# Third layer's self attention in a four-layer decoder: the three turns of the loop over pairs of batches, as a loop or written out

**Profiler page.** One profiled execution on the slowest core, in us unless ns is written; L12 is line 12 of the kernel. 1 busy time (PEld: TensorE's weight loads), 2 busy tenths in 40 slices (PEclk: granted clock), 3 DMA queues, 4 the chain that ended last, 5 costly groups with the idle time before them and its releaser, 6 DMA issues. The chain is left out here.

```text
span 2309.7 us, 40574 instructions
## 1 busy us (share of the span) xinstructions
PE 1926.5 (83%) x12996; PEld 1312.7 (57%) x12996; DVE 1491.2 (65%) x3988; ACT 1008.5 (44%) x2613; POOL 954.9 (41%) x1428
## 2 busy tenths in 40 slices
PE   5998569999668943899999897797997999999955
PEld 2554347888566522575666554574664565656544
DVE  5774757777588978667557675875764455554650
ACT  2664445555343322446365456221443545454512
POOL 3550235666341300545445452332664243342534
PEclk8999669999889975899999998898998999999968
DMA  1000611111130000000000000000000000000042
GB/s 41 2 1 33 268 46 16 21 20 20 30 141 1 1 1 0 1 1 0 0 0 1 1 1 1 1 1 2 1 2 6 1 1 0 0 0 0 0 139 79
DMA packets 34647, 50.92 MB, mean 22 GB/s; under 512 B 3289, under 2 KB 29017, under 8 KB 33856
## 3 DMA queue, kind: packets, MB, share of 16 engines
q1 hardware_dynamic: 26352, 40.73, 5.1%
q0 software_dynamic: 8144, 8.27, 2.1%
HBM read 39.00 MB, written 10.06 MB: 21 GB/s over the span
## 5 line engine op out<-in xcount | busy, mean ns | idle before, releaser
L3253 ACT ACTIVATE l3x_lane_p<-l3x_lane_s,l3x_lane_nmax 128x192 f32<-128x192 f32 (+1 forms) x256 | 119.1, 473 | 111.5 <-DVE l3x_lane_nmax L3311 111.5
L3100 POOL TENSOR_TENSOR l3x_lane_pc<-l3x_lane_p,l3x_lane_rec 128x128 f32<-128x128 f32 x128 | 51.3, 401 | 245.5 <-DVE l3x_lane_rec L3318 244.3
L337 POOL TENSOR_TENSOR l2a_lane_p<-l2a_lane_p,l2a_lane_weight 128x512 f32<-128x512 f32 (+1 forms) x128 | 106.0, 828 | 108.1 <-DVE l2a_lane_weight L673 105.0
L573 ACT ACTIVATE l2a_lane_p<-l2a_lane_r,l2a_lane_nmax 128x128 f32<-128x128 f32 (+1 forms) x256 | 106.0, 429 | 43.2 <-DVE l2a_lane_nmax L661 43.2
L435 PE MATMUL l2a_lane_r<-l2a_lane_kbd,l2a_lane_q 128*128 128x256 f32 (+1 forms) x256 | 107.5, 505 | 0.0
L3101 POOL TENSOR_TENSOR l3x_lane_p<-l3x_lane_p,l3x_lane_rec 128x512 f32<-128x512 f32 (+1 forms) x128 | 106.0, 828 | 0.0
L3311 DVE TENSOR_REDUCE l3x_lane_nmax<-l3x_lane_s 128x2 f32<-128x640 f32 (+1 forms) x128 | 87.8, 687 | 24.1 <-PE l3x_lane_s L3164 23.5
L1153 DVE TENSOR_REDUCE l0a_nmax<-l0a_first 128x2 f32<-128x512 f32 x128 | 82.4, 686 | 31.3 <-PE l0a_first L943 29.2
L3160 PE MATMUL l3x_lane_s<-l3x_lane_k,l3x_lane_q 64*128 64x320 f32 (+1 forms) x512 | 89.9, 428 | 10.4 <-ACT l3x_lane_p L3253 8.5
L393 PE MATMUL l2a_lane_r<-l2a_lane_xnT,L_attn_weights 128*128 128x256 f32 x384 | 91.8, 394 | 0.0
L1089 ACT ACTIVATE l0a_pt<-l0a_second 128x512 f32<-128x512 f32 x128 | 69.6, 595 | 46.2 <-PE l0a_second L963 46.1
(11 more groups left out here) (803 smaller groups left out, 5698.5 us busy)
## 6 DMA issues: line engine op xcount, KB each, us to landing
L_ffn_weights<-L_ffn SPq DMA_DIRECT2D x1, 13435.0 KB, 36.0
l3f_w<-L_ffn_W SPq DMA_DIRECT2D x16, 256.0 KB, 6.2
L_attn_weights<-L_attn SPq DMA_DIRECT2D x1, 2449.0 KB, 10.3
L_xattn_weights<-L_xattn SPq DMA_DIRECT2D x1, 2114.0 KB, 19.4
L_ffn_weights<-L_ffn SPq DMA_DIRECT2D x16, 128.0 KB, 3.7
l0f_rows<-l0f_act SPq DMA_DIRECT2D x1, 1056.0 KB, 5.4
l0f_rowv<-L_ffn SPq DMA_DIRECT2D x1, 1024.0 KB, 4.6
l0f_acc<-sb_x SPq DMA_DIRECT2D x1, 1024.0 KB, 5.2
```

The costliest lines, as they stand in the source:

```text
L337: pool.tensor_tensor(P[:, :, 0:n], P[:, :, 0:n], by[:, i % self.PR, :].unsqueeze(2).to_broadcast([128, 2, n]), ALU.mult).then_inc(self.p_d ...
L573: e = act.activation(self.P[m][:, hh, 0:n], R.bank(k)[:, hh * S:hh * S + n], ACT.Exp, bias=self.nmax[:, m, hh:hh + 1], accum_out=self.sums ...
L3253: e = act.activation(self.P[m][:, hh, :, :].rearrange("p t k -> p (t k)")[:, 0:n], self.scores[:, hh * 512:hh * 512 + n], ACT.Exp, bias=se ...
```

**Starting point.**

| | us |
|---|---|
| time, median of three runs | 2320.44 |
| time of the profiled execution | 2311.48 |
| span of the profiled execution | 2309.7 |
| TensorE busy (matmuls) | 1926.5 |
| VectorE busy | 1491.2 |
| ScalarE busy | 1008.5 |
| GpSimd busy | 954.9 |
| mean granted TensorE clock, as a share of full speed | 0.909 |

**Reference program.**

```python
def _L2_attn_ref(hidden_states, Wq, Wk, Wv, Wo, Wkc, Wg_slc, Wg_swa):
    NH, NKV, D = 16, 4, 64
    g_slc = jax.nn.sigmoid(hidden_states @ Wg_slc.T)
    g_swa = jax.nn.sigmoid(hidden_states @ Wg_swa.T)
    q = (hidden_states @ Wq.T).reshape(B, S, NH, D)
    k = (hidden_states @ Wk.T).reshape(B, S, NKV, D)
    v = (hidden_states @ Wv.T).reshape(B, S, NKV, D)
    ...
    q = q * cos + _rotate_half(q) * sin
    k = k * cos + _rotate_half(k) * sin
    k, v = jnp.repeat(k, 4, axis=2), jnp.repeat(v, 4, axis=2)
    ...
    scores = jnp.einsum('bqhd,bkhd->bhqk', q, k) * scale
    scores = jnp.where(cmask[None, None], scores, -jnp.inf)      # causal
    p = jax.nn.softmax(scores, axis=-1)
    out = jnp.einsum('bhqk,bkhd->bqhd', p, v) * (g_slc + g_swa)[..., None]
    return out.reshape(B, S, NH * D) @ Wo.T
# in the decoder: x = x + _L2_attn_ref(_layernorm(x), ...)
```

**Modification.** One line of `batches`, which writes the instruction stream of each of the four compute engines of this stage: the loop over i on the engine becomes a loop in the program that writes the instructions. Each engine then has the instructions of turns 0, 1 and 2 one behind the other, in the order in which it ran them before, with i a constant in every one of them.

```diff
@@ -700,7 +700,7 @@
         yield from beside(items(eng, i, NI, steps), start(eng, i + 1))
 
     in_turn(*(start(eng, 0) for start, items, steps in parts))
-    with eng.Fori(0, last) as i:
+    for i in range(last):
         in_turn(*(round_of(*part, i) for part in parts))
     in_turn(*(items(eng, last, 0, steps) for start, items, steps in parts))
```

**After the run.** About level: a run takes 0.42% less time than it did.

| | before | after | ratio of after to before, 95% interval |
|---|---|---|---|
| first timing, 6 runs each | 2320.64 us | 2309.97 us | 0.9958, 0.9938 to 0.9977 |
| second timing, 23 and 12 runs | 2319.55 us | 2315.42 us | 0.9979, 0.9955 to 1.0003 |

The kernel is faster by 10.7 us in the first timing and by 4.1 us in the second, where the interval takes in no change at all. The twelve runs of the second timing lie in two groups, in the order in which they are listed: the first six took 2300.6 to 2313.8 us (median 2307.9), the last six 2317.0 to 2323.0 us (median 2320.9). The kernel before has no such step (2320.1 us in its first twelve runs, 2317.6 us in the other eleven), so the 4.1 us stand between two values and not near either.

The account below looks back on a forecast made before the run. The prediction took the stage to be bound by the chain through TensorE. From 2320.4 us it took 2.8 us for register arithmetic and jumps and 2.1 us for the clock: about 2316 us, range 2308 to 2323 us.

Parts of the forecast that it names:

- Register waits: Register arithmetic ahead of waits in the turns: 0.3 us a turn in scores, as much in projections, 1.8 us in three turns.
- The jump: At loop edges VectorE idles 0.55 us before its first maximum, against 0.21 us behind the loop: 1 us saved in all.
- The clock: Score stretches of turns 1 and 2, 2.0 and 2.3 us slower at loop edges: at even chances worth 4.3 / 2 = 2.1 us.
- Fetching the longer code: Engines fetch two more turns of instructions; priced at nothing, since turn 0 was fetched fresh and ran at 46.7 us.
- The rival with its slower time: Dips stay, shifted timing brings three more of 2.3 us, here or in later stages: 2324.5 us; slower by over 0.2%: 0.12.

**Why the prediction was right in its direction, and which of its terms were off.**

**The main cause.** The change makes the stage 3.0 us shorter, 371.2 to 368.2 us where TensorE's clock was low equally long, and with the other eleven parts of the decoder left out the median falls by 2.9 us, from 398.6 to 395.7 us. At a granted clock of 0.976 to 0.977 these short kernels took 398.6 and 396.2 us, 2.4 us apart. What is saved is mostly the register arithmetic ahead of waits and addresses: with the turns written out but the number of the turn kept in a register, the stage took 370.9 us, 2.7 us more than with constants and 0.3 us less than with the loop. The whole decoder took 2318.4 us in that form against 2319.6 us with the loop, a ratio of 1.0002 (0.9982 to 1.0022), too wide an interval to show a part of 3 us by itself.

**The forecast total.** The time was forecast as 2316 us, 4.4 us less than before (its terms add up to 4.9 us), with a range of 2308 to 2323 us. It measured 2309.97 us, 10.7 us less, in the first six runs of each kernel, and 2315.42 us, 4.1 us less, in twelve more runs. Both lie in the range. About 3 us are explained by the stage. 3.0 us are a ratio of 0.9987, which is inside the interval of the second timing (0.9955 to 1.0003) and outside that of the first (0.9938 to 0.9977). The remainder of the first 10.7 us is not explained by the stage; the nearest thing at hand is the clock elsewhere, which differs between executions. That the second timing came so near the forecast is luck: its first six runs have a median of 2307.9 us and its last six one of 2320.9 us, and 2.1 us of the forecast were for a clock effect that didn't come.

**Register waits, priced at 1.8 us in three turns: right in kind, measured 1.4 to 2.7 us.** The scores were priced at 0.3 us a turn from two stretches of one trace, and measured 0.4 us (46.8 with registers, 46.4 us with constants). The projections were an estimate of the same size. In a turn with full-clock scores they go from 42.2 to 41.9 us when the registers alone are taken away, and the whole turn from 89.0 to 88.3 us. That is 0.7 us a turn and 2.1 us for three. The comparison of whole stages with the lower clock equally long gives 2.7 us, 2.1 us of it in the projections (128.2 to 126.1 us in three turns), which had been given 0.9 us: that is the part sized too small. The medians of the stage alone give 1.8 us, its runs at nearly equal clock about 1.4 us.

**The jump, priced at 1.0 us: measured 0.3 to 1.1 us.** VectorE's idle time of 0.55 us behind a jump did shrink, as forecast: to 0.04 us with constants, and, in the stage alone, to 0.15 us with the turns written out and the number of the turn in a register. Taking away the jumps alone gave 0.3 us (371.2 to 370.9 us) in the stage of the whole decoder and 1.1 us in the medians of the stage alone, where four runs spread over 1 to 7 us. Two jumps are taken, and the price came to about three edges. How much of VectorE's idle time lies on the chain isn't shown directly; with three loops of one turn each VectorE was idle for 0.31 and 0.28 us ahead of its first maximum of two turns, and at a clock of 0.977 that kernel took 396.09 us against 396.17 us written out. For both terms together 2.8 us were forecast, and 2.4 to 3.0 us measured.

**The clock, 4.3 us at even chances: the step that failed.** Both low stretches of the trace before lay at edges of the loop, and the forecast gave an even chance that they would go with the edges. They did not. With the change, three of four stretches of scores were slow in the trace (48.4, 49.2 and 47.8 us against 46.5 us), the granted clock being 0.50 just behind a boundary that no longer has a jump. With the loop, two other executions of the kernel before had three slow stretches too, and the last of them lay behind the loop (48.5 us, with a longest matmul of 1061 ns). The place is where TensorE makes the values and gates and waits between them, ahead of the first scores of each pair; it comes once a pair with or without a loop. In the first trace of the kernel before, the 4 us ahead of the place and the 2.8 us up to the first score matmul, at an edge of the loop and then ahead of the pair behind the loop:

```profile
1045.40:1049.40 4.00, 1.86 (x9) 0.91 (x7) 3.05 (x9) 3.52 (x8) 2.92 (x4) 1.00 0.00 0
1049.60:1052.40 2.80, 2.80 (x10) 1.94 (x10) 1.79 (x5) 1.02 (x3) 0.00 (x0) 0.50 0.00 0
1228.30:1232.30 4.00, 1.91 (x8) 0.82 (x6) 3.09 (x10) 3.62 (x9) 2.92 (x5) 1.00 0.00 0
1232.50:1235.30 2.80, 1.93 (x13) 1.48 (x13) 1.82 (x6) 1.02 (x3) 0.02 (x1) 1.00 0.01 3
```

The first busy time of each row is TensorE's, and the third figure from the end is the granted clock. TensorE was busy for 1.86 and 1.91 us of the 4 us, much the same, and the clock fell to 0.50 (1.2 GHz) in one case and stayed at 1.00 in the other. Whether it falls there differs between executions of one kernel: two, three and three of the four stretches were slow in the three traces with the loop, and three, two and three in those with the change. The change takes no such place away, and with the lower clock equally long in the stage it still gives its 3.0 us: the term was a price for scatter, not for the change.

The Trainium skill ("TensorE: Matmul & The Clock Gate", Part 1) says that the number of slow matmuls is run-variable, and that one kernel measured 6, 11 or 14 of them. The traces agree that it varies: three executions with the change had their stage at 368.5, 364.5 and 368.2 us, with mean clocks of 0.96, 0.98 and 0.96.

**Fetching the longer code, priced at nothing: right.** In the written-out turns 1 and 2, 16 packets of instructions were fetched where one had been, and the full-clock stretch among the written-out turns took 46.4 us, as short as the one behind the loop. The loop in turn fetched one packet in its last two turns, so its jumps led to code that was still at hand. The Trainium skill ("Runtime: NRT & Kernel Launch", Instruction fetch mechanics) describes a stall for a taken branch whose target has to be fetched first. No run here shows that case.

**The rival with its slower time, about 2324.5 us through three more low stretches**, did not come: the longest of the executions with the change took 2322.95 us. Its mechanism is at work in single executions, but elsewhere: in one of 2320.9 us the code ahead of the stage took 938.8 us at a clock of 0.85, against 927.1 us at 0.86 in the first trace of the kernel before.

**What stays open.** Behind the stage the traces with the change took 1008.7, 1009.4 and 1012.3 us, those with the loop 1013.2, 1012.2 and 1015.7 us. The code there is the same but lies elsewhere. Where the granted clock in the last feed-forward part was the same (0.63), the loop took 1012.2 us and the change 1012.3 us, so the code isn't faster for having moved. In two of the three traces with the change the clock was 0.70 there. Whether the change brings that about, and with it part of the first 10.7 us, isn't settled by three executions of each kernel. A loop kept as it is with only the code behind it moved was not tried.

**What to carry to other kernels.**

Writing out a loop whose body runs 90 us saved about 1 us a turn, most of it because waits and addresses became constants; look at the waits of the engine on the chain, and don't price the jump first. Before a slow place in a trace is put down to an edge, look whether it also appears where no edge is, and trace the kernel a second time. Where one execution scatters by 10 us and the change is worth 3 us, run its stage alone or compare stages at equal time at the lower clock.

**What the runs showed of the hardware that was not expected.**

- The scatter between executions of one program is larger than what most small changes bring. The same code ahead of the stage took 925.0, 934.1 and 938.8 us in three executions of one kernel, with granted clocks of 0.87, 0.85 and 0.85.
- Low stretches recur in patterns. Two executions of the kernel before had the same stage to 0.01 us (371.23 and 371.22 us), while a third had 369.44 us.
- A low stretch of the clock costs 64 score matmuls and what goes with them 1.4 to 2.8 us, by where it falls: 48.5 to 48.9 against 46.8 us with the loop, 47.8 to 49.2 against 46.4 us with the change.
- A register kept for counts costs most in the projections, 0.7 us a turn (128.2 against 126.1 us in three turns), against 0.4 us in the scores (46.8 against 46.4 us).
- A loop of 90 us a turn on four engines ran its last two turns with one packet of instructions fetched.
